# A graph network's max layers: a copy of fixed length on ScalarE for every select of TensorE

### What is the reference?

```python
def _graph_conv(x, src, dst, W, b, R, num_nodes):
    agg = jax.ops.segment_max(x[src], dst, num_segments=num_nodes)
    agg = jnp.where(jnp.isneginf(agg), 0.0, agg)
    return agg @ W + b + x @ R

h = jax.nn.relu(_graph_conv(x, src, dst, W1, b1, R1, n))
for _ in range(NUM_LAYERS - 1):          # NUM_LAYERS = 4
    h = jax.nn.relu(_graph_conv(h, src, dst, W2, b2, R2, n))
```

### What does the change do?

PE's select number `no` waits until copy `no - 3` of a new sequence on ACT is done. ACT makes one such copy per select, 1856 elements of bf16 on one partition from one broadcast element, each after the completion of the one before. ACT's conversions, activations and copies, which stood behind each other in a list of their own, are placed among these copies at the select after which PE has made what they need.

```diff
+        PACE = 1856
+        PACE_LEAD = 3
...
+            pace = sb("c_pace", [1, PACE], BF16)
...
+            paced = sem("c_paced")
...
                 for layer in range(LAYERS):
                     for m in range(3):
                         convert(layer, 0, m)
-                    for n in range(TILES):
+                    for n in range(SELECTS):
                         c, m = n // CHUNK + 1, n % CHUNK
                         if c < CHUNKS_OF and m in (0, 2, 4):
                             convert(layer, c, m // 2)
-                    for a in range(RANGES):
-                        if layer == 0:
-                            copy_own(2 * a)
-                            copy_own(2 * a + 1)
-                        if a < RANGES - 1:
-                            for half in HALVES:
-                                activate(layer, a, *half)
-                            if layer < LAYERS - 1:
-                                for half in HALVES:
-                                    copy_back(layer, a, *half)
-                        else:
-                            for half in HALVES:
-                                activate(layer, a, *half)
+                        if layer == 0 and n % TILES - 1 in OWN_AT:
+                            copy_own(2 * (n // TILES) + OWN_AT.index(n % TILES - 1))
+                        for a in range(RANGES - 1):
+                            if n == STAGED_AT[a] + 2 * STEP + 1:
+                                activate(layer, a, *HALVES[0])
+                            if n == STAGED_AT[a] + 3 * STEP + 1:
+                                activate(layer, a, *HALVES[1])
                                 if layer < LAYERS - 1:
-                                    copy_back(layer, a, *half)
+                                    copy_back(layer, a, *HALVES[0])
+                            if n == STAGED_AT[a] + 4 * STEP + 1 and layer < LAYERS - 1:
+                                copy_back(layer, a, *HALVES[1])
+                        if layer or n:
+                            act.wait_ge(paced, layer * SELECTS + n)
+                        act.copy(pace[0:1, :], bc(ones[0:1, 0:1], [1, PACE])).then_inc(paced, 1)
+                    for half in HALVES:
+                        activate(layer, RANGES - 1, *half)
+                        if layer < LAYERS - 1:
+                            copy_back(layer, RANGES - 1, *half)
...
+                    if no >= PACE_LEAD:
+                        pe.wait_ge(paced, no - PACE_LEAD + 1)
                     if no >= 3:
                         pe.wait_ge(taken, no - 2)
                     for part in range(3):
```

### What does the profiler show before the change?

How to read it: one execution, slowest core, us unless ns; L and a number is a source line. 1 busy time by engine, 2 the same in 40 slices (tenths; PEclk the granted TensorE clock), 3 DMA queues, 4 the chain that set the end, 5 groups by cost and what they waited for, 6 DMA issues and landing times. The chain is left out here.

```text
span 5560.6 us, 51665 instructions
## 1 busy us (share of the span) xinstructions
PE 3748.4 (67%) x16577; PEld 1781.1 (32%) x16577; DVE 4004.8 (72%) x6785; ACT 859.8 (15%) x2421; POOL 3311.8 (60%) x3300
## 2 busy tenths in 40 slices
PE   6680126656555508999995877868786878767775
PEld 5540112212222204444442433323332333323332
DVE  7979929766666617888885967777676867777775
ACT  0010011000000007676673100010000100010000
POOL 0120054777777753333343777777777777777776
PEclk9999958877787759989997989989898989989897
DMA  5719654544344319999996533343333533344432
GB/s 213 297 64 407 268 154 142 147 113 126 119 128 124 112 30 210 180 191 189 195 193 147 151 119 122 121 124 115 115 117 105 145 109 121 113 130 121 128 118 79
DMA packets 367939, 820.12 MB, mean 147 GB/s; under 512 B 101885, under 2 KB 222547, under 8 KB 367491
## 3 DMA queue, kind: packets, MB, share of 16 engines
q0 software_dynamic: 145712, 329.41, 26.3%
q1 hardware_dynamic: 172564, 408.70, 21.1%
q10 hardware_dynamic: 49392, 78.70, 4.9%
HBM read 579.98 MB, written 236.57 MB: 147 GB/s over the span
## 5 line engine op out<-in xcount | busy, mean ns | idle before, releaser
L2164 PE MATMUL c_wide<-c_choice,c_parts 128*128 128x512 fp8e4 (+1 forms) x8232 | 1753.7, 369 | 559.7 <-DVE c_even L2252 236.7
L2038 POOL DMA_INDIRECT c_ring<-table,near x1720 | 1694.1, 985 | 535.2 <-issue 530.0
L2164 PEld LDWEIGHTS c_wide<-c_choice,c_parts 128*128 128x128 bf16 x8232 | 796.3, 101 | 1493.1 <-issue 330.6
L2252 DVE TENSOR_TENSOR c_even<-c_even,c_wide 128x896 f32<-128x896 f32 x672 | 725.3, 1079 | 49.9 <-PE c_wide L2164 45.3
L2252 DVE TENSOR_TENSOR c_odd<-c_odd,c_wide 128x896 f32<-128x896 f32 x644 | 695.1, 1079 | 48.3 <-PE c_wide L2164 44.2
L1325 PE MATMUL a_wide<-a_choice,a_parts 128*128 128x512 fp8e4 (+1 forms) x2058 | 487.6, 386 | 337.1 <-DVE a_hidden L1411 312.1
L1733 PE MATMUL b_agg<-b_mass,b_h_row 128*128 128x512 f32 (+1 forms) x1372 | 596.2, 572 | 164.2 <-DMA b_mass<-masks 163.5
L1694 ACT ACTIVATE b_mass<-b_onehot,mask_r 128x128 f32<-128x128 bf16 x2058 | 625.7, 388 | 265.4 <-DVE b_onehot L1756 265.2
L1672 POOL DMA_DIRECT2D b_mass<-masks x343 | 296.7, 865 | 548.4 <-ACT b_mass L1694 507.8
L2276 DVE TENSOR_TENSOR c_ring<-c_ring 128x256 f32<-128x256 f32 (+8 forms) x468 | 250.2, 535 | 488.4 <-DMA c_ring<-table,near 488.0
L1204 POOL DMA_INDIRECT a_ring<-table_a,near x430 | 456.1, 1061 | 235.8 <-issue 130.4
(11 more groups left out here) (284 smaller groups left out, 3376.2 us busy)
## 6 DMA issues: line engine op xcount, KB each, us to landing
masks<-n_zeros SPq DMA_DIRECT2D x196, 784.0 KB, 20.5
b_mass<-masks POOLq DMA_DIRECT2D x343, 448.0 KB, 7.6
c_choice<-chosen SPq DMA_DIRECT2D x196, 784.0 KB
a_pick_row<-picks ACTq DMA_DIRECT2D x343, 224.0 KB
chosen<-a_choice SPq DMA_DIRECT2D x49, 784.0 KB, 5.4
c_ring<-table,near POOLq DMA_INDIRECT x1720
c_source<-table SPq DMA_DIRECT2D x28, 448.0 KB, 5.7
a_ring<-table_a,near POOLq DMA_INDIRECT x430, 3.6
```

Source lines behind the costliest of these rows:

```text
L2038: pool.indirect_dma_start(ring[:, at + j, :], None, table1[layer % 2], bass.IndirectOffsetOnAxis(near[:, u, j:j + 1], 0)).then_inc(landed[ ...
L2164: last = pe.matmul(wide[q][:, lo_c:hi_c], parts[:, s, part, :], choice[e][:, s % CHUNK, lo_c:hi_c], start=(part == 0), stop=(part == 2))
L2252: dve.tensor_tensor(side[:, :], side[:, :], found, ALU.max).then_inc(taken, 1)
```

### What were the times without the change?

| what | value |
|---|---|
| median of 3 runs | 5571.35 us (5570.71 to 5573.02) |
| the profiled execution's own time | 5562.33 us |
| its span in the profile | 5560.6 us |
| PE busy | 3748.4 us (67%) |
| DVE busy | 4004.8 us (72%) |
| ACT busy | 859.8 us (15%) |
| POOL busy | 3311.8 us (60%) |
| DVE's max of a select (L2252), mean of one | 1079 ns |
| POOL's gathers (L2038), x1720 | 1694.1 us, 985 ns each, 535.2 us idle before them |
| ACT's activation (L2103), x56 | 35.5 us, 634 ns each |
| DVE's wait for gathers (L2276) | 488.0 us |

### What happened to the run time?

The kernel now needs 1.9% more time.

The changed kernel takes 5676.76 us (median of 8 runs, 5671.97 to 5682.91), the kernel before 5571.43 us beside it: a ratio of 1.0192, 95% interval 1.0181 to 1.0203, so 105 us slower. The profiled executions lie 116.5 us apart by their spans (5677.1 and 5560.6 us); 4.5 us of that arose before the first select of the max layers, and the profiled run of the kernel before was a quick one (5562.33 us).

What follows compares the result with a forecast made beforehand. GpSimd bounded the max layers before; ACT's pace would bound them after. Selects ending 50 us later, less some 11 us in the tail, make 39 us a layer, some 155 in all: 5725 us, range 5640 to 5800.

Steps and rivals of the forecast that it cites:

- What bounded the kernel before: Max layers: GpSimd's gathers and the issue gaps between them are nearly the whole chain of waits; PE's selects have slack.
- One copy costs 1.78 us: ACT, each 1856-element copy: 1.74 us if one partition costs what 128 do, plus 0.04; 343 take 611 us.
- The 0.04 us added for a dependent step: ACT's copies, each waiting for the one before: a dependent step adds some 0.04 us to 1.74 us.
- The strongest way to the other side: ACT's one-partition, one-element copy costs under 1.6 us; GpSimd still bounds, time stays 5571 us; chance of same time 0.10.
- ACT's own work adds 31 us: ACT's list per layer: 18 casts (17 us) and 24 shorter operations of about 0.6 us (14 us) join the copies.
- The selects end 50 us later: Max layer, PE's selects: they end near 639 us after PE's start instead of 589, with PE three copies ahead.
- The tail gives 11 us back: Layer's end: the last gathers, awaited until 4276 before, will have landed, which saves some 11 us.
- The sum: Max layers: net 39 us lost a layer, layer 0 with more copies, the last with fewer; some 155 us in all.
- ACT's 14 more copies of the nodes' own rows: Layer 0, the first max layer: 14 more copies on ACT than the 343 of a layer; no separate time given.

### Why was the prediction right, and where it was off?

The prediction was 5725 us in a range of 5640 to 5800, slower at 0.84. The kernel took 5676.76 us: slower, and inside the range, by 105 us (1.9%) and not by some 155 (2.8%).

**The main cause.** ScalarE's list of work for one max layer became longer than the time that GpSimd, which had set the layer until then, leaves to it: 628 us against 589. The copies take 343 x 1.766 us = 605.7 us (17 of them took 30.02 us in the timeline of the kernel after), and with ACT's own work (22 us) the list runs 627.8 us from its first copy to the end of its last, where the selects used to pass in 589 and GpSimd's gathers set the pace. The copies do no work that the result needs. With copies of 2112 elements in place of 1856 the kernel took 5966.14 us, 289 us more for 292 us of longer copies; with 1616 it took 5579.61, some 7 us above the kernel before beside it (5572.97): a copy took 1.535 us there and 0.028 to the next, and 343 x 1.563 + 22 = 558 us fit under 589.

**What bounded the kernel before (right).** GpSimd's gathers and the gaps between them were said to be nearly the whole chain of waits, with slack for PE's selects. DVE's wait for gathers fell from 488.0 to 0.3 us, and the share of POOL in the chain that ended last from 33% to 0%.

**One copy costs 1.78 us (right to 1%).** Its 1.74 us were worked out from a cast of 896 elements (937 ns) and an activation of 6272 (5477 ns), 128 partitions each, and measured 1736 ns and 28 ns before the next, on one partition from one broadcast element. The 0.04 us added for a dependent step came from no row; it measured some 0.03. The Trainium skill, "ScalarE: Activation LUTs", section "What ACT_TABLE_LOAD costs", has 186 ns and 0.833 ns an element for an activation with immediate operands; for 1856 elements that is an estimate of 1732 ns, and the trace agrees with it (1736 ns). The strongest way to the other side, that one partition and one source element make the copy cheaper, didn't happen.

**ACT's own work adds 31 us (the step that was mis-sized; measured 22).** The prediction added 18 casts of source chunks and 24 shorter operations of a layer, each at its full duration. In the timeline of the kernel after:

```profile
4373.35 3.50 ACT L2139 CAST c_pace<-ones 1x1856 bf16<-1x1856 f32 x2
4376.75 0.93 ACT L2093 CAST c_parts<-c_source 128x896 bf16<-128x896 f32 x1
4377.59 5.27 ACT L2139 CAST c_pace<-ones 1x1856 bf16<-1x1856 f32 x3
```

The cast starts 0.10 us before the copy ahead of it ends, and the next copy starts 0.09 us before the cast ends; that copy's wait for the copy before the cast is long met, so its gap of 28 ns goes too. A cast of 0.93 us adds 4377.59 - 4373.35 - 2 x 1.766 = 0.71 us to the list, not its whole 0.93. For 18 casts that is 13 us in place of 17. If a shorter operation of 0.57 us on average loses the same 0.22 us, 24 add 8 us in place of 14; together that is 21 of the 22 us measured. The same section of the Trainium skill puts the overlap of activations back to back at about 93 ns; the trace agrees (0.10 and 0.09 us).

**The selects end 50 us later (measured 37).** This is the sum of the two terms above: 5 us too much for the copies (611 against 605.7) and 9 us for the own work; about 1 us of other parts goes the other way.

**The tail gives 11 us back (measured 13.8).** The prediction said that the last gathers of a layer, for which its end had waited, would have landed before the selects are done. That held: GpSimd issued its last gather 10 us before DVE's merge of the selects and then stood idle for 18.4 us before it could store. The tail from that merge to the last store shrank from 31.4 to 17.6 us.

**The sum.** 37.0 - 13.8 = 23 us a layer, where 39 had been forecast for each. The second, third and last layers lost 23 to 24 us. The first lost 41. The prediction had only ACT's 14 more copies of the nodes' own rows as a difference there, and with them it is now 4.3 us longer than the second (658.9 against 654.5). But before it was 13.6 us shorter than the second (617.7 against 631.3). GpSimd's gathers, which set the time then, had begun 18 us ahead of PE's first select; a layer that ACT's list sets has nothing from such a start. This is read from the traces, and no run tested it by itself. Over four layers the profiles give 112 us and the medians 105, for 155.

**What does not carry it.** With ACT's own work in the new order, but no copies and no wait for them, the kernel took 5569.32 us, a ratio of 1.0001 to the kernel before. PE's wait for the copies isn't the main part either: without it, but with the copies in ACT's list, the kernel took 5661.45 us, 88 of the 105 us, because the last activations of a layer stand behind the copies.

### What carries over to other kernels?

A pacing operation is a resource like any other: sum the list of the engine that carries it, its own work included, and compare that with the time which the bounding engine leaves in that stage, from the first select to the last, and not with the period of the whole layer. Here 628 us stood against 589, though the layer lasted 631. Where operations of one engine follow each other without depending on each other, take the difference of their starts and not their durations; and a pace slower than that of the engine which bounds the kernel becomes the bound itself, here copies that nothing needs. A head start that the old bound had in one stage may then be worth nothing, as in the first layer here.

### What did the runs show of the hardware that was not expected?

With PE held to the copies its selects came at a steady pace and the clock that it was granted was higher, which bought nothing where PE was not the bound. The stretches of one layer each, first of the kernel before, then after, then with PE not held to the copies (stretch, its length, busy us and count of PE, PEld, DVE, ACT and POOL, granted clock, share and rate of the DMA):

```profile
4299.00:4930.00 631.00, 474.38 (x2212) 222.69 (x2212) 459.88 (x562) 34.41 (x50) 478.48 (x483) 0.89 0.39 120
```
```profile
4368.00:5023.00 655.00, 482.00 (x2212) 199.88 (x2212) 474.29 (x562) 623.14 (x392) 479.01 (x483) 0.98 0.38 115
```
```profile
4356.00:5008.00 652.00, 464.31 (x2212) 224.96 (x2212) 455.26 (x562) 623.64 (x393) 481.62 (x484) 0.87 0.39 116
```

With one select every 1.77 us PE ran at 0.98, nearly the whole stretch at the higher of its two levels (1.2 and 2.4 GHz); with the same copies on ACT but PE not waiting for them it was 0.87. PE ran ahead there and then stood still for activations that stood behind copies in ACT's list (up to 22.8 us before a product, and DVE waited up to 25.3 us for PE). A matmul of the selects went from 369 to 356 ns by the mean, in a stage where PE was not what ended last. Of the copies' load on ACT the other engines felt little: DVE's maximum of a select went from 1079 to 1086 ns, and a gather from 985 to 988.
